# ScalarE scales the first four gathered rows of each head in place, VectorE adds the other twelve onto them two beats later

## The chip, the cores and the metric

The kernel runs on one core of one Trainium2 chip. The metric is device time in microseconds (us) of one execution. The kernel before takes 11229.18 us, the median of three runs (11221.19 to 11231.39). The profile comes from one further execution that took 11233.49 us.

## The reference

The input is a batch of 128 sequences of 256 steps with 64 channels. A strided depthwise convolution with normalisation halves the steps to 128; four residual blocks follow (an attention without softmax, a product-key memory layer, a linear attention, and a mixture of experts). The change touches one part of the product-key memory layer alone. For each token and each of 8 heads, 16 of 4096 keys are chosen, with a softmax over their scores, and the rows of two tables are summed with these weights:

```python
kv_scores, indices = _pk(x, Wq_pk, pk_keys)            # softmax of 16 scores, 16 indices, for each head
ind = indices + offsets[None, None, :, None]
k = jnp.einsum('bnhk,bnhkd->bnhd', kv_scores, keys_table[ind])
v = jnp.einsum('bnhk,bnhkd->bnhd', kv_scores, values_table[ind])
```

## The kernel before, in words

The batch is worked on in 64 pairs of sequences. A pair is one round of 160 beats (`BEATS`), about 175 us on the chip. Five heads of eight are "dense": their weighted sum is a matrix product over the whole table, 32 steps of it for each head (`dense`). Every two beats TensorE makes two rank products (L1414), ScalarE a Relu on them in PSUM (`penalty`, L1169), TensorE two more products onto the same bank (`exponents`, L1423, which waits for the Relu), ScalarE an Exp to SBUF (L1174), and TensorE, some beats later, two products with the table (L1436). Below, u counts these double steps; Relu u is due at beat 2u+1.

The other three heads are "gathered". GpSimd fetches the 16 chosen rows of 128 floats (64 of the key table, 64 of the value table) for each of 128 tokens with 16 indirect DMAs (`gather`, L654) into one of three slots of `gath`. VectorE weighs them (`weigh`, L931 to L950): four rows are multiplied in place by their weights (L938), the other twelve are multiplied and added onto these four in three groups of four (L943), and two additions (L947, L949) make the sum in `kv` and release the slot (`summed`). With three heads and two sequences there are six such sums in a round, m = 0 to 5, with 4 + 12 + 2 instructions each.

Each engine's program is written out in the order of due times. `over_pairs` gives for every round one chain of steps for each kind of work (`front`, `select`, `prep`, `tail`, `back`, `weigh`, `sums`, `dense`); each step names its due beat, and `interleave` always takes the step that is due first. Nothing is reordered at run time: an engine that waits for a semaphore holds up all that stands behind it in this order. `at_weigh(m)` is beat 6, 32.67, 59.33, 86, 112.67 and 139.33 for m = 0 to 5.

Steps of the other chains that stand near these beats and are named below:

- ScalarE: the copy of the scores for VectorE's search (L1144, due 5.2); the copy of a finished dense head out of PSUM (L1180, due 9.7, for which TensorE's first product of the next head waits); the Exp of the attention, two heads at a time (L1242, the last two due 32.77), for which TensorE's transposes wait (L1514); the attention's copies (L1248, due 58.8) and a copy of the input (L1118, due 59.0); the copies of the dense heads' maps (L1160, due 112.4 and 114.4); the logarithm and exponential that make a reciprocal root (L1110, L1112, due 111.0) and a second such pair (L1277, due 119.9), which waits for VectorE's variance `b_var` (L1027).
- VectorE: the maximum of the second attention's keys (L989, due 85.3, waits for TensorE's L1544); the search for the top 16 (L814, L819, due 87.1 and 89.1); the operand of TensorE's L1559 (L1001, due 100.4); a Newton step for the reciprocal root and what follows it (L671 to L1017, due 113.4, waits for L1112); steps of the index computation (L865, due 114.4; L869, L871, due 116.0); the variance (L1021 to L1030, due 116.4); more of the search (L880, due 119.0); and the operand of TensorE's L1340 (L689, due 133.0).

Of the kernel before, what the change touches and what calls it, by code (L numbers as in the profile page):

```python
# [13 lines left out]
ALU = mybir.AluOpType  # L14
ACT = mybir.ActivationFunctionType
# [7 lines left out]
HEADS, SIDES, SUBKEYS, DKEY = 8, 2, 64, 32  # L23
GROUPS = SIDES * HEADS
TOPK = 16
# [12 lines left out]
GATHERED = HEADS - DENSE  # L38
# [20 lines left out]
RING = 3  # L59
# [86 lines left out]
LANES = 4  # L146
# [7 lines left out]
def at_weigh(m):  # L154

    return at_gather(m + 1, 0) + 6


def at_gather(m, k):

    return GATHER_AT + GATHER_STEP * (TOPK * m + k)


def after_dense(d):

    ready = CHUNKS * (d + 1) + LAG
    return ready + 0.7, ready + 3.25
# [26 lines left out]
def interleave(*chains):  # L194

    due = [[next(chain, None), chain] for chain in chains]
    while True:
        left = [d for d in due if d[0] is not None]
        if not left:
            return  # L200
        nearest = min(left, key=lambda d: d[0])
        nearest[0] = next(nearest[1], None)


def over_pairs(eng, front, select, prep, tail, back, weigh, sums, dense):

    def period(own, before, ahead, later):
        chains = []  # L210
        if before is not None:
            chains.append(tail(before))
        if own is not None:
            chains.append(prep(own))
        if before is not None:
            chains.append(back(before))
        if ahead is not None:
            chains.append(select(ahead))
        if later is not None:
            chains.append(front(later))  # L220
        if own is not None:
            chains += [weigh(own), sums(own), dense(own)]
        interleave(*chains)

    def numbered(n):
        return Pair(n, n // 2, n % 2) if 0 <= n < PAIRS else None

    interleave(front(numbered(0)))
    interleave(select(numbered(0)), front(numbered(1)))
    period(numbered(0), None, numbered(1), numbered(2))  # L230
    with eng.Fori(0, (PAIRS - 4) // 4) as it:
        for q in range(4):
            period(*(Pair(4 * it + q + k, 2 * it + (q + k) // 2, (q + k) % 2) for k in (1, 0, 2, 3)))
    for n in range(PAIRS - 3, PAIRS + 1):
        period(numbered(n), numbered(n - 1), numbered(n + 1), numbered(n + 2))
# [6 lines left out]
def build(nc, x, rows, conv_m, attn_w_src, wqpk_t, keys_t, wq, table, wo, wqkv, wout, wr, w1, b1_t, w2, dense_t, out):  # L242
    ctx = ExitStack()

    def sb(name, shape, dt=F32):
        return ctx.enter_context(nc.sbuf_tensor(name, shape, dt))

    def sem(name):
        return ctx.enter_context(nc.semaphore(name))
# [77 lines left out]
    kv_w = [sb(f"kv_w{p}", [T, 2 * HEADS, TOPK]) for p in range(2)]  # L327
# [25 lines left out]
    gath = sb("gath", [T, RING, TOPK, KV])  # L353
# [93 lines left out]
    kv_w_ready = sem("kv_w_ready")  # L447
    idx_ready = sem("idx_ready")
    gathered = [[sem(f"gathered{p}_{m}") for m in range(2 * GATHERED)] for p in range(2)]
    summed = sem("summed")  # L450
    bank_free = sem("bank_free")
    pieces_ready = sem("pieces_ready")
# [213 lines left out]
    def _(dve):  # L666
        V = nc.vector
        V_sync = dve.drain
# [261 lines left out]
        def weigh(pair):  # L930
            for m in range(2 * GATHERED):  # L931
                p, h = divmod(m, GATHERED)
                rows = gath[:, (2 * GATHERED * pair.par + m) % RING, :, :]
                share = kv_w[pair.par][:, HEADS * p + h, :]
                yield at_weigh(m)
                dve.wait_ge(gathered[pair.par][m], 16 * TOPK * pair.half + 16 * TOPK)
                for k in range(LANES):
                    V.tensor_scalar(rows[:, k, :], rows[:, k, :], share[:, k:k + 1], None, ALU.mult)  # L938
                V_sync()
                for first in range(LANES, TOPK, LANES):  # L940
                    yield at_weigh(m) + first / LANES
                    for k in range(LANES):
                        V.scalar_tensor_tensor(rows[:, k, :], rows[:, first + k, :], share[:, first + k:first + k + 1],  # L943
                                               rows[:, k, :], ALU.mult, ALU.add)
                    V_sync()
                yield at_weigh(m) + TOPK / LANES
                V.tensor_tensor(rows[:, 0:2, :], rows[:, 0:2, :], rows[:, 2:4, :], ALU.add)  # L947
                V_sync()
                V.tensor_tensor(kv[pair.par][:, p, :, h, :], rows[:, 0, :].rearrange("t (s c) -> t s c", s=2),  # L949
                                rows[:, 1, :].rearrange("t (s c) -> t s c", s=2), ALU.add).then_inc(summed, 1)  # L950
# [137 lines left out]
        V.reciprocal(rank_inv[:, :], rank_left[:, :])  # L1088
        V_sync()
        over_pairs(dve, front, select, prep, nothing, back, weigh, nothing, nothing)  # L1090

    @block.scalar
    def _(act):
        A = nc.scalar
# [10 lines left out]
        for c in range(2):  # L1105
            last = A.copy(score_w[:, 512 * c:512 * c + 512], px[:, c, :])
# [75 lines left out]
        def keep_dense(pair, d):  # L1182
            if d == 0:
                act.wait_ge(kv_w_ready, pair.n + 1)
            act.wait_ge(dense_tr, DENSE * pair.n + d + 1)
            for p in range(2):
                g = HEADS * p + GATHERED + d
                last = A.activation(kv[pair.par][:, p, :, GATHERED + d, :],  # L1188
                                    p_g[:, 128 * p:128 * p + 128].rearrange("t (s c) -> t s c", s=2), ACT.Copy,
                                    scale=fin_r[pair.par][:, g:g + 1])  # L1190
            last.then_inc(bank_free, 1)
# [21 lines left out]
        def nothing(pair):  # L1213
            return iter(())

        def sums(pair):
            for kind, k in BANK_ORDER:
                if kind == "dense" and k < DENSE - 1:
                    yield after_dense(k)[1] + 1.15
                    keep_dense(pair, k)  # L1220

        def back(pair):
# [70 lines left out]
                last.then_inc(hid_ready, 1)  # L1293
            A.preload_act_table_set("natural_log_exp_and_others")

        over_pairs(act, front, select, prep, tail, back, nothing, sums, dense)

    @block.tensor
    def _(pe):
# [351 lines left out]
```

## Time and profile before

| | |
|---|---|
| median of three runs | 11229.18 us |
| the profiled execution, whole | 11233.49 us |
| its span, first to last instruction | 11231.7 us |
| mean granted share of TensorE's clock | 0.977 |
| TensorE matmul busy | 10198.3 us (91%) |
| VectorE busy | 8724.0 us (78%) |
| ScalarE busy | 7603.8 us (68%) |
| GpSimd busy | 6220.2 us (55%) |
| DMA queues, busy share | 20% and 14% |

TensorE is busy nearly all the time, the others have gaps. Shares of the whole span don't tell which engine sets the pace in which part of a round; for that the chain of waits and the order of time within one round are read.

### The profile page before, as it was taken

Reading aid. Unit: us, or ns where it says so; the run is one execution under the profiler, and the core shown is the slowest. Engines: PE = TensorE matmul, PEld = TensorE weight load, DVE = VectorE, ACT = ScalarE, POOL = GpSimd, SP = SyncE. Lnnn points to the kernel's source line nnn. Section 1 sums busy time; section 2 is a strip of 40 time slices with the busy share of each in tenths; the row PEclk is TensorE's granted clock in tenths of the full one; section 3 lists DMA queues with packets and bytes.
Section 4 is the critical chain, followed back from the end, with each engine's and each line's share of the span. In section 5 each row is a group of like instructions: output and inputs, shape, how many; then the busy total and the mean of one; then the engine's idle time right before and its main releaser. Section 6 shows DMA issues by size and latency. Waiting matters only on the chain.

```text
span 11231.7 us, 260917 instructions
## 1 busy us (share of the span) xinstructions
PE 10198.3 (91%) x72608; PEld 8045.6 (72%) x72608; DVE 8724.0 (78%) x41793; ACT 7603.8 (68%) x17491; POOL 6220.2 (55%) x6186
## 2 busy tenths in 40 slices
PE   5999999999999999999999999999999999999998
PEld 4777777777777777777777777777777777777776
DVE  7877778778787787787877877778778778787783
ACT  4666666766666666666666676666666766667665
POOL 5555555555555555555555555555555555555553
PEclk9999999999999999999999999999999999999998
DMA  2333333333333333333333333333333333333332
GB/s 77 101 100 99 99 100 99 101 97 103 99 102 99 99 99 100 98 103 99 101 99 100 99 101 99 102 100 100 98 100 100 102 97 103 99 101 100 99 100 70
DMA packets 603741, 1107.29 MB, mean 99 GB/s; under 512 B 158672, under 2 KB 175568, under 8 KB 602192
## 3 DMA queue, kind: packets, MB, share of 16 engines
q1 hardware_dynamic: 405328, 686.35, 19.8%
q0 software_dynamic: 196608, 403.05, 14.0%
q8 instruction: 635, 10.40, 0.4%
q14 instruction: 882, 7.23, 0.2%
q10 hardware_dynamic: 288, 0.27, 0.0%
HBM read 1084.90 MB, written 4.19 MB: 97 GB/s over the span
## 4 chain that ended last, share of the span: by engine, by line
PE 53%; DVE 20%; ACT 15%; issue 7%; DVEq 4%; ACTq 1%; POOL 0%; DMA 0%; POOLq 0%
PE p_d L1436 19%; PE p_s L1414 6%; PE p_g L1378 5%; PE p_s L1423 5%; ACT ew L1174 4%; ACT p_s L1169 3%; DVE gath L943 3%; PE p_f L1362 2%; ACT prob L1242 2%; PE p_x L1585 2%; PE p_x L1521 2%; PE p_x L1578 2%; DVE rank_hot L915 1%; PE p_x L1559 1%; PE p_x L1507 1%
## 5 line engine op out<-in xcount | busy, mean ns | idle before, releaser
L654 POOL DMA_INDIRECT gath<-in_table,idx x6144 | 6196.0, 1008 | 4890.9 <-PE p_d L1436 3781.6
L1436 PE MATMUL p_d<-ew,tab 128*128 128x256 f32 x20480 | 5724.4, 391 | 2.3 <-ACT dense_t_sb L1180 1.8
L1169 ACT ACTIVATE p_s<-p_s 128x512 f32<-128x512 f32 x5120 | 3054.7, 597 | 2550.7 <-PE p_s L1414 2511.2
L1436 PEld LDWEIGHTS p_d<-ew,tab 128*128 128x128 f32 x20480 | 3418.1, 193 | 344.8 <-issue 23.9
L1174 ACT ACTIVATE ew<-p_s 128x512 f32<-128x512 f32 x5120 | 3076.9, 601 | 133.0 <-PE p_s L1423 131.5
L1423 PE MATMUL p_s<-mov,piece_sel 128*128 128x256 f16 x10240 | 1976.1, 275 | 267.3 <-ACT p_s L1169 264.4
L1414 PE MATMUL p_s<-mov,rank_sel 128*128 128x256 f16 x10240 | 1974.6, 275 | 35.2 <-issue 30.4
L1414 PEld LDWEIGHTS p_s<-mov,rank_sel 128*128 128x128 f16 x10240 | 965.7, 100 | 818.0 <-issue 244.8
L943 DVE SCALAR_TENSOR_TENSOR gath<-gath,kv_w 128x128 f32<-128x128 f32 x4608 | 1308.1, 345 | 64.3
L1423 PEld LDWEIGHTS p_s<-mov,piece_sel 128*128 128x128 f16 x10240 | 964.6, 98 | 506.8 <-ACT p_s L1169 386.3
L915 DVE TENSOR_TENSOR rank_hot<-iota_k,rank_key 128x2048 f16<-128x2048 f16 x640 | 777.1, 1222 | 83.6 <-issue 71.1
L1378 PEld LDWEIGHTS p_g<-ident_rank,rank_hot 128*128 128x128 f16 x10240 | 673.3, 103 | 161.1 <-issue 78.9
L1378 PE MATMUL p_g<-ident_rank,rank_hot 128*128 128x128 f16 x10240 | 729.6, 228 | 33.4 <-ACT kv L1188 29.1
L755 DVE MAX8 top<-sim 128x8 f32<-128x64 f32 x2048 | 291.7, 212 | 514.7 <-ACT sim L1144 513.8
L922 DVE TENSOR_TENSOR rank_hot<-rank_hot,rank_val 128x1024 f16<-128x1024 f16 x640 | 424.2, 688 | 29.4 <-issue 0.9
L763 DVE FIND_INDEX8 top_i<-top,sim 128x8 uint32<-128x64 f32 x2048 | 410.0, 219 | 0.0
L938 DVE TENSOR_SCALAR gath<-gath,kv_w 128x128 f32<-128x128 f32 x1536 | 341.6, 294 | 87.4 <-DMA gath<-in_table,idx 73.1
L785 DVE FIND_INDEX8 top_i<-top,sim 128x8 uint32<-128x64 f32 x2048 | 407.5, 219 | 2.3 <-issue 0.3
L771 DVE MATCH_REPLACE8 sim<-top,sim 128x64 f32<-128x64 f32 x2048 | 402.9, 208 | 0.0
L1242 ACT ACTIVATE prob<-p_x,neg_max 128x128 f32<-128x128 f32 x1024 | 386.0, 409 | 11.9 <-DVE neg_max L962 11.9
L1160 ACT CAST mov<-p_g 128x512 f16<-128x512 f32 x640 | 392.2, 613 | 1.1 <-PE p_g L1388 0.6
L1180 ACT COPY dense_t_sb<-p_d 128x256 f32<-128x256 f32 x320 | 120.7, 377 | 320.2 <-PE p_d L1436 320.2
(238 smaller groups left out, 12264.8 us busy)
## 6 DMA issues: line engine op xcount, KB each, us to landing
tab<-in_dense_t SPq DMA_DIRECT2D x2560, 256.0 KB
gath<-in_table,idx POOLq DMA_INDIRECT x6144
xin<-in_x SPq DMA_DIRECT2D x64, 128.0 KB, 2.2
out<-h_out SPq DMA_DIRECT2D x64, 64.0 KB
row_consts<-in_rows SPq DMA_DIRECT2D x1, 548.0 KB, 4.2
w_sb<-in_w SPq DMA_DIRECT2D x1, 512.0 KB, 7.0
w_sb<-in_w ACTq DMA_DIRECT2D x1, 256.0 KB, 4.6
gath<-in_wqpk_t SPq DMA_DIRECT2D x1, 256.0 KB, 5.9
```

Source lines behind the costliest of these rows:

```text
L654: G.indirect_dma_start(out=gath[:, slot, k, :], out_offset=None, in_=table[:, :], in_offset=bass.IndirectOffsetOnAxis(ap=idx[pair.par][:, ...
L763: V.max_index(tops_i[:, h, 0:8], tops[:, h, 0:8], sim[:, u, h, :])
L915: V.tensor_tensor(hots[p].rearrange("t r s c i -> t (r s) c i"), iota_k[:, :].rearrange("t (c i) -> t c i", i=2)[:, None, :, :].to_broadca ...
L922: V.tensor_tensor(hots[p][:, :, 0, :, :], hots[p][:, :, 0, :, :], rank_val[:, DENSE * p + d, :, None, :].to_broadcast([T, TOPK, SUBKEYS // ...
L943: V.scalar_tensor_tensor(rows[:, k, :], rows[:, first + k, :], share[:, first + k:first + k + 1], rows[:, k, :], ALU.mult, ALU.add)
L1169: A.activation(bank[:, :], bank[:, :], ACT.Relu, scale=-STEEP).then_inc(penalty_ready, 1)
L1174: A.activation(ew[:, slot:slot + 2, :].rearrange("m c t -> m (c t)"), p_s[u % PS_RING][:, :], ACT.Exp, scale=-1.0).then_inc(weights_ready, 1)
L1242: last = A.activation(prob[:, a, hp, :], px[:, a, T * hp:T * hp + T], ACT.Exp, bias=neg_max[:, h:h + 1], accum_out=row_sum[:, a, hp:hp + 1])
L1378: last = M(p_g[:, T * p:T * p + T], rank_hot[p][:, r, :, :].rearrange("t s i -> t (s i)"), ident_rank[:, r, :], start=(r == 0), stop=(r == ...
L1414: last = M(p_s[u % PS_RING][:, 2 * T * i:2 * T * i + 2 * T], rank_sel[:, k + i, :], mov[mov_slot(d)][:, 0, :], start=(i == 0), stop=False, ...
L1423: last = M(p_s[u % PS_RING][:, 2 * T * i:2 * T * i + 2 * T], piece_sel[:, k + i, :], mov[mov_slot(d)][:, MAP_OF[layout], :], start=False, ...
L1436: M(p_d[:, 0:2 * T], tab[:, u % TAB_RING, i, :], ew[:, c % EW_RING, :], start=(k == 0), stop=(k == CHUNKS - 1)).then_inc(product_done, 1)
```

## The change

ScalarE gets a chain `weigh` of its own in place of `nothing`. At its start it waits once for the round's weights (`kv_w_ready`). For each m it waits for the gather, scales the first two rows half a beat ahead of `at_weigh(m)` and the other two half a beat behind it, with a Copy activation whose scale is one number for each partition, from SBUF to SBUF in place, and raises the new semaphore `seeded`. VectorE loses its four multiplications and the drain behind them and waits for `seeded` instead of the gather. Its three groups of L943 move from 1, 2 and 3 beats behind `at_weigh(m)` to 2, 3 and 4, its last two additions from 4 to 5.

```diff
+    seeded = sem("seeded")
@@ VectorE, weigh
-                yield at_weigh(m)
-                dve.wait_ge(gathered[pair.par][m], 16 * TOPK * pair.half + 16 * TOPK)
-                for k in range(LANES):
-                    V.tensor_scalar(rows[:, k, :], rows[:, k, :], share[:, k:k + 1], None, ALU.mult)
-                V_sync()
+                yield at_weigh(m) + 2
+                dve.wait_ge(seeded, 2 * GATHERED * pair.n + m + 1)
                 for first in range(LANES, TOPK, LANES):
-                    yield at_weigh(m) + first / LANES
+                    yield at_weigh(m) + 1 + first / LANES
...
-                yield at_weigh(m) + TOPK / LANES
+                yield at_weigh(m) + 1 + TOPK / LANES
@@ ScalarE
+        def weigh(pair):
+            act.wait_ge(kv_w_ready, pair.n + 1)
+            for m in range(2 * GATHERED):
+                p, h = divmod(m, GATHERED)
+                rows = gath[:, (2 * GATHERED * pair.par + m) % RING, :, :]
+                share = kv_w[pair.par][:, HEADS * p + h, :]
+                yield at_weigh(m) - 0.5
+                act.wait_ge(gathered[pair.par][m], 16 * TOPK * pair.half + 16 * TOPK)
+                for k in range(LANES):
+                    if k == LANES // 2:
+                        yield at_weigh(m) + 0.5
+                    last = A.activation(rows[:, k, :], rows[:, k, :], ACT.Copy, scale=share[:, k:k + 1])
+                last.then_inc(seeded, 1)
-        over_pairs(act, front, select, prep, tail, back, nothing, sums, dense)
+        over_pairs(act, front, select, prep, tail, back, weigh, sums, dense)
```

## Rows read from the trace of the kernel before

**Rows 1.** Page, chain that ended last: shares of the span by engine.
```profile
PE 53%; DVE 20%; ACT 15%; issue 7%; DVEq 4%; ACTq 1%; POOL 0%; DMA 0%; POOLq 0%
```

**Rows 2.** Waits: who waited for whom, us in total, times, longest us.
```profile
PE p_s L1423 <- ACT p_s L1169: 264.4, 315, 2.7
...
ACT b_log L1277 <- DVE b_var L1027: 156.8, 63, 2.7
...
PE p_x L1559 <- DVE prob_t L1001: 136.4, 63, 2.7
...
DVE gath L938 <- DMA gath<-in_table,idx: 73.1, 69, 6.2
```

**Rows 3.** Chain in order of time, 5412 to 5440: start us, us, what.
```profile
5437.95 0.33 PE p_f L1340
```

**Rows 4.** Groups by form on ScalarE: line, names, shape, count | busy us, mean ns.
```profile
L1188 ACT ACTIVATE kv<-p_g,fin_r 128x128 f32<-128x128 f32 x640 | 201.7, 376 | 0.5 <-PE p_g L1443 0.5
...
L1149 ACT COPY h<-h_new 128x128 f32<-128x128 f32 x64 | 18.0, 282 | 0.0
...
L1271 ACT COPY l_v_t<-p_x 128x128 f32<-128x128 f32 x64 | 17.1, 267 | 0.0
```

**Rows 5.** Timeline about m = 0: start us, us, engine line op tiles count.
```profile
5303.93 0.61 ACT L1174 ACTIVATE ew<-p_s 128x512 f32<-128x512 f32 x1
...
5304.58 0.58 ACT L1169 ACTIVATE p_s<-p_s 128x512 f32<-128x512 f32 x1
...
5305.55 0.38 ACT L1180 COPY dense_t_sb<-p_d 128x256 f32<-128x256 f32 x1
5305.98 0.48 PE L1436 MATMUL p_d<-ew,tab 128*128 128x256 f32 x1
```

**Rows 6.** Timeline about m = 1.
```profile
5328.60 0.29 ACT L1242 ACTIVATION_READ_ACCUMULATOR prob<-p_x,neg_max 128x1 f32 x1
...
5328.94 1.09 PE L1514 MATMUL p_x<-ident,prob 128*128 128x128 f32 x8
```

**Rows 7.** Timeline about m = 2.
```profile
5358.68 0.63 ACT L1169 ACTIVATE p_s<-p_s 128x512 f32<-128x512 f32 x1
...
5359.20 2.34 DVE L943 SCALAR_TENSOR_TENSOR gath<-gath,kv_w 128x128 f32<-128x128 f32 x8
5359.37 0.39 PE L1423 MATMUL p_s<-mov,piece_sel 128*128 128x256 f16 x2
```

**Rows 8.** Timeline about m = 3.
```profile
5385.19 0.29 DVE L989 TENSOR_REDUCE neg_kmax<-p_x 128x1 f32<-128x128 f32 x1 [0.93 <-PE p_x L1544]
...
5386.27 0.87 DVE L938 TENSOR_SCALAR gath<-gath,kv_w 128x128 f32<-128x128 f32 x4
5386.34 0.59 ACT L1174 ACTIVATE ew<-p_s 128x512 f32<-128x512 f32 x1
...
5387.22 1.15 DVE L943 SCALAR_TENSOR_TENSOR gath<-gath,kv_w 128x128 f32<-128x128 f32 x4
...
5388.45 1.00 DVE L819 MAX8 fin<-cand 128x8 f32<-128x50 f32 x8
...
5389.36 2.33 DVE L943 SCALAR_TENSOR_TENSOR gath<-gath,kv_w 128x128 f32<-128x128 f32 x8
```

**Rows 9.** Timeline about m = 4.
```profile
5416.48 0.60 ACT L1174 ACTIVATE ew<-p_s 128x512 f32<-128x512 f32 x1
...
5416.85 1.14 DVE L943 SCALAR_TENSOR_TENSOR gath<-gath,kv_w 128x128 f32<-128x128 f32 x4
5416.95 0.59 ACT L1160 CAST mov<-p_g 128x512 f16<-128x512 f32 x1
...
5418.06 0.81 DVE L865 TENSOR_TENSOR sim<-sim 128x1248 f16<-128x1248 f16 x1
...
5418.94 2.35 DVE L943 SCALAR_TENSOR_TENSOR gath<-gath,kv_w 128x128 f32<-128x128 f32 x8
...
5425.14 0.09 DVE L880 MATCH_VALUE_LOAD cand<-fin,cand 128x8 f32 x1
```

## The prediction, made before the changed kernel was run

> **What bounds the kernel now.** I read the chain of waits first. It gives TensorE the largest share, but VectorE has a fifth and ScalarE less [rows 1], so no single engine sets the pace everywhere. The waits table says the same from the other side: TensorE waits for the Relu of ScalarE (L1423 for L1169) and, once in each of 63 rounds, for VectorE (L1559); ScalarE itself is held by VectorE's variance at L1277, again once in a round [rows 2]. So I read one round, that from about 5300 to 5475 us, in order of time. The counts of 63 say that the rounds are alike. Its chain has two parts. From the reduction L989, which waits for TensorE, to the product L1340 it lies on VectorE almost without a break, 5385.19 to 5437.95, some 53 of 175 us [rows 3, 8]; m = 3 and 4 stand in this part. In the rest it goes to and fro between TensorE and ScalarE, and VectorE has idle time; m = 0, 1, 2 and 5 stand there. Hence the two halves of the change are priced in different places: what VectorE loses counts at m = 3 and 4, what ScalarE gains counts at m = 0, 1 and 2.
>
> **Price of one added activation.** The nearest row is L1188: also a Copy of 128x128 numbers whose scale is one number for each partition, but out of PSUM. It takes 376 ns, and 320 pairs of it are busy 201.7 us, so a pair takes 0.63 and the second starts 0.63 - 0.376 = 0.254 us behind the first [rows 4]. A plain copy out of SBUF takes 15 ns more than one out of PSUM (L1149 against L1271) [rows 4]. I take p = 0.27 us from start to start and 0.39 from start to end. Ends for p: 0.16 if the scale costs nothing beyond L1149's 282 ns (0.254 - 0.094, with 0.28 to the end), and 0.376 if nothing overlaps.
>
> **m = 0: 0.90 us.** All four activations (due 5.5 and 6.5) come between the copy L1144 and Relu u = 3 (due 7). ScalarE then runs without a pause up to L1180, and TensorE's L1436 starts at 5305.98, 0.05 behind the end of L1180 at 5305.93: no slack. On the way one Exp is followed by a Relu 0.65 us later [rows 5], while an Exp elsewhere lets the next start after 0.47 [rows 9]; that 0.18 takes up some of the delay. 4 x 0.27 - 0.18 = 0.90.
>
> **m = 1: 0.54 us.** Two activations (due 32.17) stand ahead of the last two heads of the first Exp (L1242, due 32.77). The last of these ends at 5328.89, and TensorE's transposes L1514 begin at 5328.94 [rows 6]: no slack, 2 x 0.27. The other two come when ScalarE next waits for TensorE, and cost nothing; without that cover they would cost another 0.54.
>
> **m = 2: 0.54 us.** Two activations (due 58.83) stand between L1248 and L1118, ahead of Relu u = 29, which ends at 5359.31; L1423 starts at 5359.37 [rows 7]. No slack: 0.54. The other two stand ahead of Relu 30, which TensorE needs only after the long products of L1521. VectorE now waits for `seeded` here: Relu 29 starts at 5359.22, a Relu and an Exp follow at about 0.48 each, the last activation starts at 5360.45 and ends at 5360.84, where VectorE's first L943 began at 5359.20 [rows 7], so it falls behind by an estimated 1.7 us. It has 0.93 us to spare at L989 [rows 8], and L989 comes 0.54 later for TensorE's sake: together 1.47, so this lag is nearly covered; what is left, some 0.2, I leave to the range.
>
> These three sum to 1.98 us a round. They fall before L989, where VectorE waits for TensorE, so nothing later takes them up.
>
> **m = 3: -0.07 us.** VectorE loses L938, which takes 5387.22 - 5386.27 = 0.95 us of its chain [rows 8]. Now the search L819 (0.91 to the next group, 5388.45 to 5389.36) comes ahead of the first L943, so VectorE is there at 5386.27 + 0.91 = 5387.18. But ScalarE's four activations begin behind the Exp of 5386.34, at 5386.81; the last starts 0.81 later and ends at 5388.01; with 0.05 for the semaphore (as from L1242 to L1514 [rows 6]) VectorE starts at 5388.06, having waited 0.88. Less the 0.91 already done that is 5387.15, against 5387.22 [rows 8]. The gain is spent on the wait. That Relu u = 43 is late costs TensorE some 0.3 us, which it would otherwise spend waiting for VectorE a little later.
>
> **m = 4: +0.47 us.** Without L938 VectorE does its Newton step, L1017 and L865 first, then waits. ScalarE's first two activations (due 112.17) push all behind them by 0.54, and the second two (due 113.17) take the place of the L1160 of 5416.95 [rows 9]: they start at 5417.49 and 5417.76, end at 5418.15, and VectorE starts its first L943 at 5418.20. Before, the stretch from that L943 (5416.85) to L880 (5425.14) took 8.29 us, of which L865's 0.88 (5418.06 to 5418.94) now lies ahead of the wait [rows 9]. 5418.20 + 7.41 = 5425.61, 0.47 later than before. One step gains on the way: the last L943 and both additions move behind the variance L1027, which comes about 0.8 us earlier, and ScalarE's wait at L1277 (156.8 us in 63 rounds, 2.5 each [rows 2]) is shorter. That is given back: everything up to L1340 is still to be done by VectorE in one queue, and L1340 starts when it is done [rows 3].
>
> **m = 5, and the rest.** At m = 5 VectorE has time, and ScalarE waits for TensorE before Relu 69 and 70 in this round, so two activations at a time fit: 0, and 0.5 if that cover is gone. ScalarE now stands behind the gathers; VectorE's waits for these are 73.1 us in all [rows 2], which bounds this from above if they land no later; I take 0. The wait for `kv_w_ready` at the start of the round is for weights that VectorE makes near beat 97 of the round before: 0. `summed` comes one beat later, and by the due times the gather that needs the slot has over 15 beats left: 0 on GpSimd's queue.
>
> **The sum.** 0.90 + 0.54 + 0.54 - 0.07 + 0.47 = 2.38 us a round; 63 rounds (the first has no attention or variance beside it) give 150 us. The profiled execution took 11233.5, so 11383.5; that is 4.3 above the median of the runs, which gives **11379 us** (+1.3%). With p = 0.16 the same steps give 0.46 + 0.32 + 0.32 - 0.51 + 0.03 = 0.62, 39 us, 11268; with 0.376 they give 1.32 + 0.75 + 0.75 + 0.24 + 0.77 = 3.83, 241 us, 11470.
>
> L1188's row has 376 ns for one scaled Copy [rows 4]. The Trainium skill (ScalarE: Activation LUTs, "What ACT_TABLE_LOAD costs") gives 186 ns + 0.833 ns an element + 93 ns for each pointer operand, 386 ns here, and says that neighbours overlap by about 93 ns: the row agrees for one, but its pairs overlap by more, 0.12 us. By the page's 0.293 the sum would be about 171 us, 11400. The same page ("Rules for kernel authors") gives plain multiplications to VectorE rather than ScalarE, and so speaks against this change; L938 and L1188 bear it out, 0.95 us for four against 4 x 0.254.
>
> **Rivals.** *Faster, 11109:* the chain through VectorE loses its 0.95 twice a round, and ScalarE's additions hide in its idle time: 63 x 1.9 = 120 us less. For it speaks that L938 stands on that chain at m = 3 and 4; against it that ScalarE ends the four at m = 3 0.88 us after VectorE wants them. It decides at 5387.18: if ScalarE is done by then, the gain is real; the starts without slack at m = 0, 1, 2 would also have to be an accident of this round. *No change, 11235:* VectorE gains its 1.9, and m = 0 to 2 cost 1.98; the difference is 5 us. *Slower still, 11452:* ScalarE, unlike VectorE, is waited for all the time, and the gathers' waits pass to it in full, 73 us on top.
>
> **How the numbers follow.** The forecast, with the bounds of p that are not extreme (0.2 to 0.33), has 0.66; faster 0.13; no change 0.10; slower still 0.11. The range 11230 to 11450 takes in the forecast and no change, and leaves out faster and part of slower still. A measurement of this kernel can tell about 0.2%, 22 us, from no change: faster 0.13, same 0.10, slower 0.77.
>
> **What would show it.** In the profile after: 1536 new activations of about 0.39 us on ScalarE, busy time there up by about 410 us, on VectorE down by about 340; VectorE's L943 waiting for ScalarE's `gath` at m = 2, 3 and 4, about 0.9 us each at 3 and 4; TensorE's waits for ScalarE up by about 2 us a round, in L1423 u = 3 and 29, L1436 behind L1180, and L1514; L1277's wait shorter by about 1 us, L1340's longer. The forecast is wrong if VectorE does not wait for `seeded` at m = 3 and 4, if p is far from 0.27, or if the waits of TensorE at m = 0 to 2 do not grow.

## The result, and the profile after

The changed kernel takes 11539.17 us (median of four runs, 11535.33 to 11542.04), the kernel before 11229.22 beside it: 310 us more, a ratio of 1.0279 (95% interval 1.0264 to 1.0293). The forecast was 11379, slower by 150, with a range up to 11450. The direction held, the size did not: the time lies 89 us above the range. One run of e10 below had a granted clock of 0.50 throughout and took 19911 us; it is left out, and its row has the median of the other three.

Lines of the changed kernel are shifted: L943 is L941 now, L671 L672, L1112 L1110, L1169 L1167, L1277 L1289, L1340 L1352, L1423 L1435, L1436 L1448, L1559 L1571, L1565 L1577; the new activations are L1225. The page's chain of the changed kernel, which answers to [rows 1], and the group of the new activations (line, names, shapes, count | busy us, mean ns | idle ahead):

```profile
PE 52%; ACT 23%; DVE 13%; issue 8%; DVEq 3%; ACTq 1%; DMA 0%; POOL 0%; POOLq 0%
```

```profile
L1225 ACT ACTIVATE gath<-gath,kv_w 128x128 f32<-128x128 f32 x1536 | 527.8, 415 | 5.1 <-DMA gath<-in_table,idx 4.6
```

ScalarE's share of the chain went from 15 to 23%, VectorE's from 20 to 13: what VectorE was relieved of now stands on ScalarE, and more. ScalarE is 416 us busier (8020.1), VectorE 333 less (8391.1), as forecast. The gathers' waits did not pass to ScalarE (4.6 us, where VectorE had 73.1), so the rival "slower still" is out.

The waits of the changed kernel (who waited for whom: us in total, times, longest us), in answer to [rows 2]:

```profile
DVE gath L941 <- ACT gath L1225: 337.9, 267, 4.9
...
PE p_s L1435 <- ACT p_s L1167: 252.7, 506, 1.5
...
DVE b_tmp L672 <- ACT b_rstd L1110: 233.5, 65, 5.9
...
PE p_x L1577 <- DVE xn L1035: 162.2, 63, 6.2
...
PE p_x L1571 <- DVE prob_t L999: 130.3, 63, 2.2
...
ACT b_log L1289 <- DVE b_var L1025: 74.7, 63, 2.6
```

Two of these were smaller before, and stand so in the waits of the kernel before:

```profile
DVE b_tmp L671 <- ACT b_rstd L1112: 132.0, 51, 5.9
...
PE p_x L1565 <- DVE xn L1037: 33.5, 24, 6.2
```

ScalarE's wait for `b_var` is shorter by 82 us, as forecast. In its place TensorE waits for VectorE's `xn` in every round, 162 us where it was 33, and VectorE's Newton step waits 101 us more for the root. Neither is in the forecast.

**Where in a round.** I took the start of every product L1423 of number u, counted from the round's first, and averaged the difference between the two traces over 53 of the 64 rounds, the sixth to the 58th; all counts of rounds below are of these 53. The mean round is 4.89 us longer, 172.79 to 177.68. TensorE loses 1.00 us at m = 0, 0.60 at m = 1, 0.57 at m = 2, then +0.38 and -0.52 about m = 3: 2.0 by u = 47, nearly the forecast. Behind that come +0.6 between u = 51 and 52, +0.5 up to u = 56, -2.1 from there to u = 62, +3.4 between u = 62 and 64, and +0.4 in what follows. So the miss stands about m = 4, between u = 51 and 64.

**The clock there.** The view that shows it is that of stretches, from the start of L1423 u = 51 to that of u = 52, round by round. It holds some 74 products, L1559 among them (from, to, length; busy us and instructions of TensorE, its weight loads, VectorE, ScalarE and GpSimd; TensorE's granted clock; DMA). The kernel before, the round of the forecast second:

```profile
5232.07:5239.54 7.47, 5.34 (x74) 4.68 (x72) 7.06 (x12) 1.46 (x3) 2.91 (x4) 1.00 0.24 74
5402.74:5410.15 7.41, 5.34 (x75) 4.68 (x72) 7.03 (x12) 1.46 (x3) 2.86 (x4) 1.00 0.23 72
5572.67:5583.33 10.66, 8.59 (x75) 7.43 (x73) 10.04 (x17) 1.46 (x3) 3.12 (x4) 0.68 0.20 58
5746.05:5757.06 11.01, 8.58 (x74) 7.43 (x72) 10.31 (x18) 1.46 (x3) 3.78 (x4) 0.69 0.20 58
```

The changed kernel:

```profile
5371.73:5382.38 10.65, 8.58 (x74) 7.43 (x72) 10.03 (x17) 1.46 (x3) 3.40 (x4) 0.68 0.20 58
5549.08:5559.74 10.66, 8.59 (x75) 7.43 (x72) 10.04 (x17) 1.46 (x3) 3.54 (x4) 0.68 0.19 58
5726.51:5737.17 10.66, 8.58 (x75) 7.43 (x72) 10.04 (x17) 1.46 (x3) 3.59 (x4) 0.68 0.21 59
```

The same products take 7.4 us at a granted clock of 1.00, that is at 2.4 GHz throughout, and up to 11.0 where part of them runs at 1.2 GHz (9.1 us in a few rounds, 10.7 or 11.0 in most). Ahead of the fall TensorE has waited 1.5 us for `l_a` (L1554) and 2.1 for `prob_t` (L1559). The rounds of the kernel before are not alike: in 40 of 53 the clock falls here, and the round that the forecast read (5402.74) is one of the other 13. In the changed kernel it falls in all 53. The same two kinds of rounds show on VectorE, in the timelines of the kernel before (start us, us, engine line op tiles [idle us ahead <- releaser]): the forecast's round,

```profile
5415.15 0.21 DVE L671 SCALAR_TENSOR_TENSOR b_tmp<-b_mv,b_rstd 128x2 f32<-128x2 f32 x1 [0.15 <-issue]
```

and the next one:

```profile
5588.09 0.16 DVE L671 SCALAR_TENSOR_TENSOR b_tmp<-b_mv,b_rstd 128x2 f32<-128x2 f32 x1 [3.23 <-ACT b_rstd L1112]
```

ScalarE's root stands in order behind the Relus that wait for these products. Where they run slowly the root is late, and VectorE waits 2.8 us for it in the median round, 0.15 in the forecast's (1.7 to 3.3 in the 40 rounds with a fall, 0.15 in each of the other 13). The timeline of VectorE in the changed kernel:

```profile
5741.65 0.16 DVE L672 SCALAR_TENSOR_TENSOR b_tmp<-b_mv,b_rstd 128x2 f32<-128x2 f32 x1 [3.97 <-ACT b_rstd L1110]
...
5743.30 0.81 DVE L866 TENSOR_TENSOR sim<-sim 128x1248 f16<-128x1248 f16 x1
5745.27 2.35 DVE L941 SCALAR_TENSOR_TENSOR gath<-gath,kv_w 128x128 f32<-128x128 f32 x8 [1.17 <-ACT gath L1225]
...
5756.67 0.48 DVE L1035 SCALAR_TENSOR_TENSOR xn<-xn,b_rstd,row_consts 128x64 f32<-128x64 f32 x2
```

The 0.95 us of L938 that VectorE no longer spends has only lengthened its wait for the root, to 3.97 here; the mean of the rounds with a fall rises from 2.68 us to 3.63, by 0.95. The 1.17 us for `seeded` comes on top, all of it on the way to `xn`.

The second place is that of u = 60 to 64. The kernel before, then the changed kernel, same view:

```profile
5424.98:5432.10 7.12, 7.12 (x35) 5.41 (x35) 6.01 (x41) 4.98 (x11) 3.11 (x4) 0.76 0.24 67
...
5771.50:5778.26 6.76, 5.60 (x34) 4.37 (x35) 5.45 (x39) 5.10 (x11) 3.58 (x5) 1.00 0.30 85
```

```profile
5573.88:5583.71 9.83, 7.27 (x34) 5.43 (x35) 8.50 (x54) 5.47 (x12) 4.74 (x5) 0.83 0.26 79
5751.31:5761.15 9.84, 7.28 (x35) 5.44 (x36) 8.51 (x55) 5.48 (x12) 4.75 (x5) 0.83 0.25 79
```

Before, TensorE waits 2.2 us for the Relu at u = 60 and, in some rounds, a little for `xn`; now it is 1.0 and 2.5. Before, the clock falls about the first of these waits in 33 of 53 rounds, now behind the second in 40. From u = 60 to the end of a round TensorE has 2.1 us at the lower clock before and 3.4 after; from u = 51 to 52 it has 4.7 and 6.2.

### The profile page after: what moved, and what is told of

It is laid out like the page before. It is cut to its first block, busy times and chain, and to the rows that moved or that the text cites. A ratio compares the mean times of both kernels' runs of the same rounds, so it can differ in the third digit from the quotient of the medians.

```text
span 11533.6 us, 260957 instructions
## 1 busy us (share of the span) xinstructions
PE 10316.8 (89%) x72608; PEld 8091.8 (70%) x72608; DVE 8391.1 (73%) x40257; ACT 8020.1 (70%) x19027; POOL 6213.7 (54%) x6186
## 4 chain that ended last, share of the span: by engine, by line
PE 52%; ACT 23%; DVE 13%; issue 8%; DVEq 3%; ACTq 1%; DMA 0%; POOL 0%; POOLq 0%
PE p_d L1448 18%; ACT ew L1172 6%; PE p_s L1426 6%; PE p_g L1390 5%; ACT p_s L1167 5%; PE p_s L1435 4%; DVE gath L941 3%; ACT gath L1225 3%; ACT prob L1254 3%; PE p_f L1374 2%; PE p_x L1597 2%; PE p_x L1533 2%; PE p_x L1590 2%; PE p_x L1571 1%; PE p_x L1519 1%
## 5 line engine op out<-in xcount | busy, mean ns | idle before, releaser
L1448 PE MATMUL p_d<-ew,tab 128*128 128x256 f32 x20480 | 5760.4, 392 | 26.8 <-ACT dense_t_sb L1178 23.1
L1167 ACT ACTIVATE p_s<-p_s 128x512 f32<-128x512 f32 x5120 | 3054.7, 597 | 2427.6 <-PE p_s L1426 2399.8
L1448 PEld LDWEIGHTS p_d<-ew,tab 128*128 128x128 f32 x20480 | 3435.9, 194 | 380.0 <-ACT dense_t_sb L1178 44.0
L1435 PE MATMUL p_s<-mov,piece_sel 128*128 128x256 f16 x10240 | 1975.3, 275 | 253.0 <-ACT p_s L1167 252.7
L941 DVE SCALAR_TENSOR_TENSOR gath<-gath,kv_w 128x128 f32<-128x128 f32 x4608 | 1308.9, 346 | 383.4 <-ACT gath L1225 337.9
L1435 PEld LDWEIGHTS p_s<-mov,piece_sel 128*128 128x128 f16 x10240 | 948.7, 98 | 535.9 <-ACT p_s L1167 420.4
L1390 PEld LDWEIGHTS p_g<-ident_rank,rank_hot 128*128 128x128 f16 x10240 | 707.9, 107 | 170.7 <-issue 91.3
L1390 PE MATMUL p_g<-ident_rank,rank_hot 128*128 128x128 f16 x10240 | 764.9, 234 | 37.2 <-ACT kv L1186 33.5
L1225 ACT ACTIVATE gath<-gath,kv_w 128x128 f32<-128x128 f32 x1536 | 527.8, 415 | 5.1 <-DMA gath<-in_table,idx 4.6
```

The lines of the kernel that those rows point to most:

```text
L1167: A.activation(bank[:, :], bank[:, :], ACT.Relu, scale=-STEEP).then_inc(penalty_ready, 1)
L1225: last = A.activation(rows[:, k, :], rows[:, k, :], ACT.Copy, scale=share[:, k:k + 1])
L1390: last = M(p_g[:, T * p:T * p + T], rank_hot[p][:, r, :, :].rearrange("t s i -> t (s i)"), ident_rank[:, r, :], start=(r == 0), stop=(r == ...
L1435: last = M(p_s[u % PS_RING][:, 2 * T * i:2 * T * i + 2 * T], piece_sel[:, k + i, :], mov[mov_slot(d)][:, MAP_OF[layout], :], start=False, ...
L1448: M(p_d[:, 0:2 * T], tab[:, u % TAB_RING, i, :], ew[:, c % EW_RING, :], start=(k == 0), stop=(k == CHUNKS - 1)).then_inc(product_done, 1)
```

## The experiments

In the table, time at the lower clock ("low time" below) is 2 x (1 - granted clock) x span, of the profiled execution; with three decimals of the clock it is good to some 6 us. The kernels of e5, e6 and e10 to e14 are for their time alone: the products added there share a PSUM bank with the running sum of L1436 and disturb it. In e1 the first four rows enter the sum unweighted.

| run | what it is | median us | ratio to before (95%) | clock | us at lower clock |
|---|---|---|---|---|---|
| before | | 11229 | | 0.977 | 517 |
| after | the change | 11539 | 1.0279 (1.0264 to 1.0293) | 0.970 | 692 |
| e1 | VectorE's relief alone | 11124 | 0.9909 (0.9893 to 0.9926) | 0.979 | 467 |
| e2 | ScalarE's load alone | 11352 | 1.0116 (1.0099 to 1.0133) | 0.985 | 340 |
| e3 | the change without m = 4 | 11360 | 1.0123 (1.0106 to 1.0140) | 0.981 | 432 |
| e4 | the change at m = 4 alone | 11228 | 1.0010 (0.9995 to 1.0026) | 0.990 | 224 |
| e5 | before, TensorE's waits filled | 11134 | 0.9923 (0.9906 to 0.9939) | 0.994 | 134 |
| e6 | after, the same waits filled | 11370 | 1.0132 (1.0115 to 1.0149) | 0.986 | 318 |
| e10 | e6, the wait for `xn` filled too | 11287 | 1.0061 (1.0041 to 1.0081) | 0.995 | 113 |
| e7 | after, copies of m = 4 earlier | 11446 | 1.0205 (1.0184 to 1.0226) | 0.977 | 526 |
| e11, e12 | before, delayed by 5, 10 products | 11288, 11362 | 1.0064, 1.0131 (each +-0.0017) | 0.979, 0.980 | 474, 454 |
| e13, e14 | after, delayed by 3, 8 products | 11532, 11505 | 1.0268, 1.0248 (each +-0.0017) | 0.974, 0.985 | 600, 344 |
| e8 | ScalarE takes m = 3 alone, earlier | 11136 | 0.9922 (0.9906 to 0.9939) | 0.979 | 468 |
| e9 | e8, TensorE's waits filled | 11048 | 0.9851 (0.9835 to 0.9868) | 0.990 | 221 |
| e15 | e9, one more wait filled | 11048 | 0.9840 (0.9824 to 0.9856) | 0.995 | 110 |

**e1, VectorE's relief alone.**

```diff
-                yield at_weigh(m)
-                dve.wait_ge(gathered[pair.par][m], 16 * TOPK * pair.half + 16 * TOPK)
-                for k in range(LANES):
-                    V.tensor_scalar(rows[:, k, :], rows[:, k, :], share[:, k:k + 1], None, ALU.mult)
-                V_sync()
                 for first in range(LANES, TOPK, LANES):
                     yield at_weigh(m) + first / LANES
+                    if first == LANES:
+                        dve.wait_ge(gathered[pair.par][m], 16 * TOPK * pair.half + 16 * TOPK)
```

> VectorE's relief alone: the four multiplications of the first gathered rows are left out (those rows enter the sum unweighted), ScalarE is as before. Theory A (the relief is real only at m = 3; at m = 4 it lies inside VectorE's wait for ScalarE's root, 2.8 us in the median round): 63 x 0.95 = 60 us less, ratio about 0.995. Rival B (the forecast's rival 'faster': both m = 3 and m = 4 give it back to TensorE): 120 us less, 0.989. Rival C (nothing of it reaches the end): 1.000.

100 us less, between A and B. The trace has TensorE 1.1 us earlier from u = 47 on, the 0.95 of m = 3 (some 69 us in 63 rounds). Another 0.6 come between u = 51 and 52, ahead of m = 4, where the stretch takes 9.1 us in the mean instead of 9.75: there the clock falls less far. Behind that nothing is gained, so m = 4 adds nothing.

**e2, ScalarE's load alone.**

```diff
+        def weigh(pair):
+            for m in range(2 * GATHERED):
+                yield at_weigh(m) - 0.5
+                for k in range(LANES):
+                    if k == LANES // 2:
+                        yield at_weigh(m) + 0.5
+                    A.activation(copies[:, k, :], ident[:, :], ACT.Copy, scale=eps_ln[:, 0:1])
```

> ScalarE's load alone: the 24 scaled copies a round stand at the same places but copy a constant into a tile that nobody reads; VectorE is as before and waits for nothing new. Theory A (the copies cost 0.90 + 0.54 + 0.54 us at m = 0, 1, 2 as forecast, little behind that): about 2.0 to 2.4 us a round, 125 to 150 us, ratio 1.011 to 1.013. Rival B (the whole loss of 4.9 us a round is ScalarE's own lateness): 1.027. Rival C (ScalarE's idle time hides them, the new wait of VectorE costs all): under 1.003.

128 us more: theory A. The trace has it at its places, 1.02, 0.57 and 0.56 us at m = 0, 1 and 2. Load and relief together, +128 and -100, would be +28; the change costs 310. The large part is in neither alone. But the sums hold the clock's part too: e1 and e2 have 50 and 177 us less low time than the kernel before, the changed kernel 175 more. By the 78 us for some 180 of low time that the runs of e4 show below, some 170 of the 280 that are missing would be the clock's (an estimate); the rest would be that of the new wait between the engines.

**e3 and e4, the change with and at m = 4 only.**

```diff
+    SEEDS = (0, 1, 2, 3, 5)      # e4: (4,)
...
+                late = 1 if m in SEEDS else 0
+                yield at_weigh(m) + 2 * late
+                if late:
+                    dve.wait_ge(seeded, len(SEEDS) * pair.n + SEEDS.index(m) + 1)
+                else:
+                    dve.wait_ge(gathered[pair.par][m], 16 * TOPK * pair.half + 16 * TOPK)
+                    for k in range(LANES):
+                        V.tensor_scalar(rows[:, k, :], rows[:, k, :], share[:, k:k + 1], None, ALU.mult)
+                    V_sync()
...
```

> The change at m = 0, 1, 2, 3 and 5; m = 4 stays wholly on VectorE at its old due times. Theory A (m = 4 alone costs the part that the forecast missed, some 2.3 to 2.7 us a round): what is left is the forecast's 1.98 - 0.07, 120 us and at most 150, ratio 1.011 to 1.014. Rival B (the loss is spread evenly over the six places): 5/6 of 310 us, 1.023.

> The change at m = 4 alone; the other five stay on VectorE. Theory A (m = 4 costs 2.3 to 2.7 us a round by itself): 145 to 170 us, ratio 1.013 to 1.015. Rival B (it costs this only when TensorE's and ScalarE's lateness from m = 0 to 3 is added): the forecast's 0.47 or less, 30 us, 1.003. Rival C (an even share): 50 us, 1.005.

Without m = 4 the change costs 136 us, near the 120 that the forecast gives for the rest; so the miss needs m = 4. Yet alone it costs 4 us, within its error (single runs 11191 to 11269). My theory that m = 4 has a fixed price fell here. The trace of e4, of one of its fastest runs (11196), says why. TensorE does wait 2.5 us for `xn` in every round, as in the changed kernel, and behind u = 52 it loses 1.4 us a round against the kernel before; but the stretch from u = 51 to 52 takes 7.72 us on average, against 9.75 before: the clock falls in 7 of 53 rounds only. The same stretch of e4:

```profile
5224.14:5231.56 7.42, 5.35 (x75) 4.69 (x73) 7.03 (x12) 1.46 (x3) 2.86 (x4) 1.00 0.26 75
5394.63:5402.05 7.42, 5.35 (x75) 4.68 (x73) 7.04 (x12) 1.46 (x3) 2.87 (x4) 1.00 0.26 77
```

In the median of the runs gain and loss cancel. The ten runs of this one kernel say the same: their times follow their granted clocks, from 11191 us at 0.991 to 11269 at 0.983, 78 us for some 180 us more of low time. This put the clock at the head of the suspects.

**e5, e6 and e10, the waits filled.** Products that nobody reads keep TensorE at work in its waits. e5 is the kernel before with 15 of them, e6 the changed kernel with the same, e10 has 8 more ahead of the wait for `xn`.

```diff
+        def warm(times):
+            for _ in range(times):
+                M(p_d[:, 2 * T:3 * T], ident[:, :], ident[:, :], start=True, stop=True, skip_group_check=True)
...
+            if u == 60:
+                warm(3)
             pe.wait_ge(penalty_ready, TWOS * pair.n + u + 1)
...
             yield BACK["l1_o"]
+            warm(5)
             pe.wait_ge(l1_a_ready, count)
...
             yield BACK["z_mm"]
+            warm(7)
             pe.wait_ge(l1_x_ready, count)
...
             yield BACK["xn_tr"]
+            warm(8)                          # e10 alone
```

> The kernel before, with 15 more products a round on TensorE that nobody reads, put into three of its waits: 5 ahead of the product that waits for VectorE's l_a, 7 ahead of the one that waits for prob_t, 3 ahead of product u = 60 that waits for the Relu. Theory A (part of the time of both kernels is a stretch at the lower granted clock behind these waits, 6.8 us a round in the kernel before, at half the pace): most of that stretch goes and up to 3.4 us a round with it, ratio 0.981 to 0.988. Rival B (the clock is low where TensorE waits anyway and costs nothing): 1.000, or a little more for the added products.

> The changed kernel with the same 15 products in the same three waits. Theory A (of its 4.9 us a round over before, 1.3 are a longer stretch at the lower clock and 3.5 are waits: 2.1 at m = 0 to 2, 1.5 at m = 4): the stretch behind prob_t goes, 3.1 us a round, the one behind the wait for xn stays, 1.3; ratio to the kernel before 1.010 to 1.014, and 220 to 300 us above the kernel before with the same products. Rival B (clock without weight): 1.028, and 310 us above it.

> The changed kernel with the 15 added products and 8 more in TensorE's wait for xn (all of them disturb the running sum that shares their PSUM bank, so this is for its time alone). In the changed kernel TensorE's wait at u = 60 (2.2 us before) and its wait for xn (0.5) have become one of 2.6 at xn, and the clock falls behind it, 3.1 us a round at half pace. Theory A (that fall is what is left of the miss): it goes, 1.5 us a round, some 95 us less than with the 15 products alone; above the kernel before with its 15 products stay the terms of the forecast, 2.2 to 2.4 us a round, 140 to 150 us; ratio to before 1.003 to 1.007. Rival B (the clock is low there without cost, or the added products delay what follows xn): 1.013 or more.

e5 gains 88 us: the clock has weight, but less than half of the low time (517 - 134, halved, is 191), in part since TensorE, earlier now, waits longer for VectorE's `xn`: 77.3 us in all instead of 33.5. Two lines of e5's waits, then one of e6's:

```profile
PE p_x L1573 <- DVE xn L1037: 77.3, 55, 6.2
...
DVE b_tmp L671 <- ACT b_rstd L1112: 16.1, 8, 5.9
```

```profile
DVE b_tmp L672 <- ACT b_rstd L1110: 48.3, 65, 5.9
```

e6 comes out as A said, 236 us above e5. The stretch behind `prob_t` is at 1.00 in 48 of 53 rounds of e5 and in all of e6, 7.68 us on average in e5 and 7.45 in e6. There the root is no longer late: VectorE waits 0.15 us for it in the median round of e5 and 0.58 in e6 (2.8 and 3.9 without the added products). The fall behind `xn` is left, in 48 rounds of e6, and e10 takes it away. The stretch u = 60 to 64 of e10:

```profile
5441.42:5449.62 8.20, 7.38 (x50) 6.32 (x51) 6.94 (x45) 5.10 (x11) 4.36 (x5) 1.00 0.34 101
5614.54:5622.73 8.19, 7.38 (x50) 6.30 (x51) 6.94 (x45) 5.09 (x11) 4.35 (x5) 1.00 0.32 99
```

9.8 us have become 8.2, and e10 is 153 us above e5 (11286.80 - 11134.29). TensorE still waits 0.8 us for `xn` behind the 8 products, so they add no time of their own. With TensorE nearly always at its full clock on both sides (0.994 and 0.995) the change costs what the forecast said, 150: 2.0 us a round by u = 47, where the forecast has 1.91, and 0.4 behind it, where it has 0.47. Filling the waits is worth 88 us to the kernel before and 252 to the changed one; the difference, 164, is the miss of 160. (The kernel before ran beside each group of these; its medians lie between 11216 and 11229, so such sums hold to some 10 us.)

**e7, the copies of m = 4 earlier.**

```diff
+                early = 4.2 if m == 4 else 0
-                yield at_weigh(m) - 0.5
+                yield at_weigh(m) - 0.5 - early
...
-                        yield at_weigh(m) + 0.5
+                        yield at_weigh(m) + 0.5 - early
```

> The changed kernel, but the four copies of m = 4 stand 4.2 beats earlier on ScalarE (the gather has landed by then); VectorE is as in the changed kernel. Theory A (at m = 4 the relief lies inside VectorE's wait for the root, and the 1.17 us for which VectorE then waits for the copies goes in full onto the way to xn): that wait goes, xn is 0.6 to 1.2 us earlier and TensorE's wait for it as much shorter: 40 to 75 us less than the changed kernel, ratio to before 1.021 to 1.024 if the clock stays as it is. Rival B (m = 4 costs through ScalarE's other work, the wait of 1.17 is harmless): 1.028.

93 us less than the changed kernel. The waits of e7:

```profile
DVE gath L941 <- ACT gath L1226: 265.2, 201, 5.0
```

VectorE's wait at m = 4 falls from 1.17 us to 0.15 in the median round, and `xn` comes 1.2 us earlier after L989, as theory A has it. But the time doesn't show A: 0.7 of the 1.55 us that a round gains come between u = 51 and 52, ahead of the copies that were moved, where the clock falls less far, and the low time is 166 us less in all. e7 does not separate the wait from the clock.

**e11 to e14, plain delays.** Does a round fall to the lower clock because of its waits, or because of when they come?

```diff
+            if u == 10:
+                for _ in range(5):           # e12: 10; on the changed kernel e13: 3, e14: 8
+                    M(p_d[:, 2 * T:3 * T], ident[:, :], ident[:, :], start=True, stop=True, skip_group_check=True)
             pe.wait_ge(penalty_ready, TWOS * pair.n + u + 1)
```

> The kernel before with 5 added products at u = 10, where TensorE does not wait (they disturb the running sum in their PSUM bank; for the time alone): a plain delay of about 1.05 us a round, 66 us, 1.006. Theory A (how much of each round falls to the lower clock depends on when the round's waits come, so any edit that moves them changes it, by up to 1.3 us a round either way): the time is off 66 us by more than 25, and the granted clock's low time by twice that. Rival B (the low time belongs to the waits alone, which are unchanged): 66 us within 20, low time 8 us a round as before.

> The same with 10 products: a plain delay of about 2.1 us a round, 132 us, 1.012. Theory A: off 132 us by more than 25, with the low time by twice that. Rival B: 132 us within 30, low time as before.

> The changed kernel with 3 added products at u = 10 (they disturb the running sum in their PSUM bank; for the time alone), a plain delay of 0.67 us a round by the 1.11 that 5 of them took, 42 us. Theory A (in the changed kernel the stretch behind prob_t runs at the lower clock in every round because the round's length has settled so; a small delay unsettles it): the low time behind prob_t falls from 6.2 to about 4 us a round, and the kernel is no slower than the changed one, within 25 us of it. Rival B (the low time of 6.2 belongs to the change's own waits): 42 us slower, ratio to before 1.031 to 1.033, low time as in the changed kernel.

> The same with 8 products, 1.78 us a round, 112 us. Theory A: low time behind prob_t about 4 us a round, 40 to 60 us above the changed kernel, ratio 1.032 to 1.034. Rival B: 112 us above it, 1.038.

On the kernel before theory A fell. The traces show a delay of 1.11 and 2.23 us at u = 10, 70 and 140 us in 63 rounds; the medians rose by 72 and 146. On the changed kernel B fell: e13, delayed by 42 us, takes 8 us less, within its error, and e14, delayed by 113, 35 us less, which is more than A foresaw. In e13 A was wrong about the place: the low time behind `prob_t` is 5.9 us a round where it was 6.2, and what is won back lies behind `xn` (2.0 instead of 3.4). In e14 both fall, to 2.7 and 1.3. The stretch u = 51 to 52 of e14:

```profile
5699.22:5706.64 7.42, 5.34 (x75) 4.68 (x73) 7.04 (x12) 1.46 (x3) 2.87 (x4) 1.00 0.21 68
5873.54:5882.74 9.20, 6.99 (x74) 5.94 (x72) 8.58 (x17) 1.46 (x3) 3.10 (x4) 0.81 0.19 61
6053.02:6063.68 10.66, 8.59 (x74) 7.44 (x72) 10.04 (x17) 1.46 (x3) 2.93 (x4) 0.68 0.18 58
```

Rounds of both kinds again, as before the change: the clock falls in 28 of 53, not in all. The waits ahead of it are as in the changed kernel, 1.5 and 2.1 us; behind the wait for `xn`, again 2.5 us, it falls in 6 rounds where it fell in 40. So these waits alone do not decide whether the clock falls. When they come has a part in it: a delay far ahead of them was enough. That the rounds of the changed kernel have settled on a length at which each of them meets the fall, and those of e4 on one at which hardly any does, is my guess; by what rule they would settle the runs don't show.

**e8, e9 and e15, a version that is faster.** e8 moves m = 3 alone, into a pause of ScalarE, and leaves VectorE's due times as they were. e9 fills two of TensorE's waits, in columns of banks that no other engine touches then; e15 a third.

```diff
+    SEEDS = (3,)
...
+                yield at_weigh(m) + (1 if m in SEEDS else 0)
+                if m in SEEDS:
+                    dve.wait_ge(seeded, len(SEEDS) * pair.n + SEEDS.index(m) + 1)
...
+                yield at_weigh(m) - 1.05
+                act.wait_ge(gathered[pair.par][m], 16 * TOPK * pair.half + 16 * TOPK)
+                for k in range(LANES):
+                    last = A.activation(rows[:, k, :], rows[:, k, :], ACT.Copy, scale=share[:, k:k + 1])
+                last.then_inc(seeded, 1)
@@ e9, TensorE
+                M(px[:, bank, 256:384], ident[:, :], ident[:, :], start=True, stop=True)
...
-            pe.wait_ge(l1_a_ready, count)
             pe.wait_ge(values_ready, count)
+            warm(0, 5)
+            pe.wait_ge(l1_a_ready, count)
...
+            warm(1, 7)
             pe.wait_ge(l1_x_ready, count)
@@ e15
+            if u == 60:
+                warm(1, 7)
```

> ScalarE takes over the multiplications of m = 3 alone, all four together and 0.55 beats earlier than in the change, in its pause of 0.9 us ahead of Relu u = 42; VectorE keeps its old due times. Theory A (relief is real at m = 3 if the copies are done in time): VectorE does not wait for them, TensorE is about 1 us earlier at u = 47, 60 us less, ratio 0.994 to 0.996, give or take 0.006 for the stretch at the lower clock. Rival B (the copies hold up ScalarE's Relus as much as VectorE gains): 1.000 or more.

> ScalarE takes m = 3 alone, as in the run of that kind, and 12 products whose results nobody reads stand in TensorE's waits for l_a (5, behind the wait for the values, which comes first now) and for prob_t (7), in columns of banks that are free then. Theory A: the low stretch behind these waits, 4.2 us a round, goes, and some 1 to 2 us a round with it: ratio 0.980 to 0.987. Rival B (what TensorE gains there it waits for later): 0.992, as with m = 3 alone.

> As the kernel with m = 3 on ScalarE and 12 products in TensorE's waits, with 7 more, whose results nobody reads either, in the wait of 2.4 us for the Relu at u = 60. Theory A (the low stretch behind that wait, 1.7 us a round, goes): up to 0.8 us a round, ratio 0.980 to 0.985. Rival B (what is gained there TensorE waits for at xn): 0.985 to 0.988.

e8 is 86 us faster than before: VectorE waits 1.2 us in all for ScalarE's copies, and TensorE is 1.07 us earlier from u = 47 on, as in e1. e9 gains another 88. In e15 the low time halves once more, but the time stays. Its ratio lies in A's range, but it differs from that of e9 by less than its error, and the mean round is only 0.06 us shorter: TensorE comes 0.8 us earlier to u = 62 and loses it at the wait for `xn`, which grows from 48.0 us to 89.1. That is rival B. The waits of e9, then of e15:

```profile
PE p_x L1589 <- DVE xn L1043: 48.0, 32, 6.4
```

```profile
PE p_x L1591 <- DVE xn L1043: 89.1, 62, 6.4
```

In this place the way through VectorE to `xn` is the bound, not the clock.

## Why the prediction was wrong

**The price of an activation** was taken as 0.27 us from start to start; 768 pairs of L1225 have 0.293. One takes 415 ns, not 390. The Trainium skill (ScalarE: Activation LUTs, "What ACT_TABLE_LOAD costs") gives 386 ns and 0.293 us for these two: the trace agrees with the second, not with the first. By 0.293 the forecast's sum would be 171 us, still 139 short.

**m = 0, 1, 2** were right in place and mechanism. 0.90, 0.54 and 0.54 were forecast; 1.00, 0.60 and 0.57 came, which the measured 0.293 gives by the same steps (4 x 0.293 - 0.18 = 0.99; 2 x 0.293 = 0.59). VectorE waits 2.7 us for `seeded` at m = 2, half of the 337.9; it stays hidden, nearly as the forecast had it: L989, which waited 0.93 us for TensorE, hardly waits any more and starts 2.19 us later in the round, TensorE's L1544 2.15.

**m = 3** was right: VectorE waits 0.85 us for `seeded` (0.88 forecast), and TensorE nets -0.14 (-0.07).

**m = 4**, forecast at +0.47 us, is the step that failed. "The counts of 63 say that the rounds are alike" is its root: the term was read from one round [rows 9], at full clock, where VectorE waits 0.15 us for the root. In the 40 of 53 in which the clock falls it waits 1.7 to 3.3, and there the 0.95 us of L938 is not on the way to the end; its removal lengthens that wait by as much, and the wait of 1.17 us for `seeded` (0.9 forecast) is a loss in full. Between before and after `xn` comes 1.2 us later after L989. Between e5 and e6, where nearly all rounds are at full clock in this place and the wait for `seeded` is the same, it comes 0.07 us later: there the wait for the root grows by 0.43 only, and the rest of the relief counts. The waits of the kernel before had said that the root is late: L671 for L1112 in 51 rounds.

**What was not in the forecast at all** is the granted clock: its sum has no term for it, which puts it at nothing. 517 us at the lower clock became 692. Half of the difference, 87 us, is an estimate of its direct price: part of the 164 that e5 and e10 give to the clock. The rest, some 75 us, should be the relief that is hidden where the root is late (0.95 us in each of 63 rounds, 60 us, at most); that split is argued, not measured. That the clock of the changed kernel falls in every round does not follow from its waits alone, by e14; why it does stays open.

**Given back.** ScalarE's wait for `b_var` did shrink (156.8 to 74.7), and it was given back, but at `xn`, not at L1352 as the forecast had it: that wait also fell, from 67.3 us to 46.2. TensorE's idle time of u = 56 to 63 is about the same in e5 and e6, 1.77 + 1.16 and 0.31 + 2.57 us; in e6 it lies in one piece, and behind that the clock falls.

**Rivals.** "Faster" had the right half: m = 3 is worth its 0.95 us if the copies are done in time (e8). "No change" is out. "Slower still" lies nearer to the time (11452) than the forecast, but not by its reason: the gathers cost ScalarE 4.6 us, not 73. That e10 and e5 lie so near to the forecast's 150 is in part luck: the activations cost more than forecast, and m = 4 at full clock less at its place.

## What to carry to other kernels

Before a term is read from one round, look at the same stretch in several rounds with its granted clock. If the clock differs, price the term in each kind of round, for a relief that counts in one may lie inside a wait in the other. A comparison of two kernels on an engine whose clock falls behind waits is a comparison of their clocks as well; filling the waits with idle work on both sides (e5, e10) separates the two, and a plain delay (e13, e14) tests whether a loss is the edit's alone or also hangs on when its waits come. Here work handed to another engine paid where that engine has a pause before it is due (e8), not where its queue was waited for.

## What the hardware showed that I had not expected

The granted clock of a stretch with the same products behind the same waits (1.5 and 2.1 us; e14 has them in both kinds of rounds) was 1.00 in some rounds and 0.68 in others, 7.4 against 10.7 us. The Trainium skill (TensorE: Matmul & The Clock Gate, "Terms") puts the price at the low time times one half: 2 x 0.32 x 10.66 us is 6.8, half of it 3.4, and the rows differ by 3.25, so the trace agrees for the stretch. For the whole kernel it came out as an upper bound in e5: 383 us less of low time gave 88 us, not 191.

A delay made the changed kernel faster: 8 products more in each round, 113 us of work on TensorE, and 35 us less in all (11504.62 against 11539.17).

A product with a start flag into other columns of a PSUM bank spoilt the sum that was running there: with 3, 5, 8 or 10 such products at one place of a round the result comes out off by 0.16 of its size, with 15 at three places by 0.32. The Trainium skill (PSUM — Partial Sum Buffer, "The four PSUM rules") says that such a product clears the marks of the whole bank by which later ones add instead of overwriting. The runs agree: three such products do as much harm as ten.
